# Another order of the fill work in two attention streams of a decoder kernel

### Which function is being tuned?

```python
x = x + segment_attention(layernorm(x))
x = x + cross_attention_0(layernorm(x), ctx, mask)          # stream 1: "cross0", padding mask
x = x + experts(layernorm(x))
x = x + self_attention(layernorm(x))                         # stream 2: "self", causal
x = x + cross_attention_1(layernorm(x), ctx)                 # stream 2: "cross1", causal
x = x + ternary_ffn(layernorm(x))

def attention(q_in, kv_in):                                  # per batch, 16 heads of 8
    q, k, v = project(q_in, kv_in)                           # rotary turn in the cross attentions
    p = softmax(where(mask, q @ k.T * scale, -inf))
    return p @ v                                             # cross: then @ w_out + bias
```

### Which lines change?

In stream 2, `reorder` of a batch goes from the unit-3 slot of the step that issues its `stack` to the unit-2 slot of the next step; `hi`, `mid`, `stack`, `xT` and `proj` each go one unit later, so `ln` stands two units ahead of `xT`; `y_out` goes behind `rows`; `v_order` goes from unit 5 to unit 4. In stream 1, `ln` goes one unit earlier. The list `first` brings the stack of batch 1 ahead of the other batches' transposes and ahead of the values, and puts each `ln` ahead of an earlier batch's `xT`.

```diff
     fill = {step: [] for step in range(NU)}
     if causal:
-        fill[0] += [("mid", 3), ("stack", 3), ("v", 1), ("v_rows", 1)]
-        fill[1] += [("norm1", -1), ("y_back", -1)]
-        fill[2] += [("parts", 1), ("oT", -1), ("y_out", -1), ("ln", 4)]
-        fill[3] += [("rows", 1), ("xT", 4), ("reorder", 3)]
-        fill[4] += [("norm0", 0), ("proj", 4)]
-        fill[5] += [("y", -1), ("hi", 4), ("v_order", 2)]
+        fill[0] += [("hi", 3), ("v", 1), ("v_rows", 1)]
+        fill[1] += [("norm1", -1), ("y_back", -1), ("mid", 3), ("stack", 3)]
+        fill[2] += [("reorder", 2), ("parts", 1), ("oT", -1), ("ln", 4)]
+        fill[3] += [("rows", 1), ("y_out", -1)]
+        fill[4] += [("norm0", 0), ("xT", 4), ("v_order", 2)]
+        fill[5] += [("y", -1), ("proj", 4)]
     else:
         fill[0] += [("mid", 3), ("stack", 3), ("v", 1)]
         fill[1] += [("norm1", -1)]
-        fill[2] += [("oT", -1)]
-        fill[3] += [("parts", 1), ("y", -1), ("ln", 4)]
+        fill[2] += [("oT", -1), ("ln", 4)]
+        fill[3] += [("parts", 1), ("y", -1)]
         fill[4] += [("rows", 1), ("xT", 4)]
         fill[5] += [("norm0", 0)]
         fill[6] += [("proj", 4)]
@@
     first = []
     if own(0):
-        first = [("ln", 0), ("xT", 0), ("proj", 0), ("hi", 0), ("mid", 0), ("stack", 0)]
-        for g in range(1, BATCHES):
-            first += [("ln", g), ("xT", g)]
-            if g == 2:
-                first += [("proj", 1), ("hi", 1)]
-        first += [("v_all", n) for n in range(4)] + [("v_spread", 0), ("mid", 1), ("stack", 1)]
+        first = [("ln", 0), ("ln", 1), ("xT", 0), ("proj", 0), ("ln", 2), ("xT", 1), ("hi", 0), ("mid", 0), ("stack", 0),
+                 ("proj", 1), ("ln", 3), ("xT", 2), ("hi", 1), ("mid", 1), ("stack", 1)]
+        for g in range(3, BATCHES):
+            first += ([("ln", g + 1)] if g + 1 < BATCHES else []) + [("xT", g)]
+        first += [("v_all", n) for n in range(4)] + [("v_spread", 0)]
```

### What does the profiler show before the change?

One profiled execution on the slowest core, in us unless ns is written; L12 is line 12 of the kernel. 1 busy time (PEld: TensorE's weight loads), 2 busy tenths in 40 slices (PEclk: granted clock), 3 DMA queues, 4 the chain that ended last, 5 costly groups with the idle time before them and its releaser, 6 DMA issues. The chain is left out here.

```text
span 1379.9 us, 24102 instructions
## 1 busy us (share of the span) xinstructions
PE 1045.7 (76%) x8519; PEld 633.9 (46%) x8577; DVE 788.9 (57%) x1948; ACT 681.9 (49%) x1427; POOL 395.2 (29%) x498
## 2 busy tenths in 40 slices
PE   3369999998478999639999993337668878993774
PEld 2237777776234444216666662113334434551343
DVE  5646666663266666385666663244455556665575
ACT  1236666666125554537778772315444445552221
POOL 0177777774332210051211224211112222301000
PEclk9989999999679999858999996658887788997877
DMA  4400000000132120130000001243241322210001
GB/s 134 79 0 3 1 0 0 0 1 1 29 51 39 29 44 3 32 91 1 0 0 0 0 1 14 32 60 44 29 55 26 56 36 43 41 16 1 0 0 30
DMA packets 52290, 35.28 MB, mean 26 GB/s; under 512 B 12599, under 2 KB 49644, under 8 KB 52076
## 3 DMA queue, kind: packets, MB, share of 16 engines
q1 hardware_dynamic: 52204, 34.14, 14.7%
HBM read 11.51 MB, written 1.05 MB: 9 GB/s over the span
## 5 line engine op out<-in xcount | busy, mean ns | idle before, releaser
L1205 DVE TENSOR_REDUCE self_peak<-self_scores 128x4 f32<-128x1024 f32 (+1 forms) x96 | 117.1, 1223 | 92.7 <-PE self_scores L1321 91.9
L1114 ACT ACTIVATE self_probs<-self_scores 128x1024 f32<-128x1024 f32 x96 | 98.2, 1023 | 133.1 <-PE self_scores L1352 132.4
L1711 DVE TENSOR_TENSOR moe_h_low<-moe_h,moe_h_high 128x512 fp32r<-128x512 f32 x128 | 88.2, 689 | 75.3 <-ACT moe_h_high L1699 74.8
L570 ACT ACTIVATE seg_probs<-seg_scores,seg_neg_peak 128x80 f32<-128x80 f32 x256 | 80.5, 327 | 81.4 <-DVE seg_neg_peak L631 81.4
L522 POOL TENSOR_TENSOR seg_swapped<-seg_swapped,table 128x256 f32<-128x256 f32 x128 | 100.1, 782 | 63.5 <-DVE seg_swapped L628 63.5
L1205 DVE TENSOR_REDUCE cross_peak<-cross_scores 128x4 f32<-128x1024 f32 x64 | 78.1, 1224 | 52.2 <-PE cross_scores L1317 52.2
L1696 ACT ACTIVATE moe_h<-moe_h,b 128x512 f32<-128x512 f32 x128 | 84.7, 662 | 37.9 <-PE moe_h L1743 32.7
L676 PE MATMUL seg_proj<-seg_xs,seg_w_qkv 128*128 128x256 f32 x256 | 89.0, 434 | 6.5 <-ACT seg_xs L554 5.0
L1114 ACT ACTIVATE cross_probs<-cross_scores 128x1024 f32<-128x1024 f32 x64 | 65.3, 1023 | 57.7 <-PE cross_scores L1349 57.7
L1310 PE MATMUL self_scores<-stack 48*128 48x256 bf16 (+1 forms) x512 | 43.0, 272 | 53.4 <-DVE self_peak L1205 52.0
L1699 ACT ACTIVATE moe_h_high<-moe_h 128x512 fp32r<-128x512 f32 x128 | 76.7, 599 | 4.0
(11 more groups left out here) (396 smaller groups left out, 2493.2 us busy)
## 6 DMA issues: line engine op xcount, KB each, us to landing
stack<-cross_part SPq DMA_DIRECT2D x96, 64.0 KB
self_raw<-self_part SPq DMA_DIRECT2D x96, 64.0 KB
stack<-self_part SPq DMA_DIRECT2D x96, 64.0 KB
moe_raw<-in_L_ffn_W SPq DMA_DIRECT2D x16, 256.0 KB, 3.1
seg_w_qkv<-in_L_attn_W_qkv SPq DMA_DIRECT2D x1, 1536.0 KB
self_v_raw<-self_vT SPq DMA_DIRECT2D x16, 64.0 KB
out<-x SPq DMA_DIRECT2D x1, 1024.0 KB
self_y_raw<-self_oT_own SPq DMA_DIRECT2D x32, 24.0 KB
```

The source lines that it names most:

```text
L570: ins = act.activation(probs[:, r, i, :], scores[n % 2][:, A_KEYS * i:A_KEYS * i + A_KEYS], ACT.Exp, bias=neg_peak[:, r, i:i + 1], accum_o ...
L1114: act.activation(probs[:, u % RING, :], pairs[pair_of["exp", g, n]][:], ACT.Exp, scale=w["scale"])\
L1205: dve.reduce_max(to, heads, AX.X).then_inc(max_free, 1)
L1711: dve.tensor_tensor(h_part[1][:, s % RING, :], h_ps[s % RING][:], h_part[0][:, s % RING, :], ALU.subtract).then_inc(h_low, 1)
```

### How long did it take before?

| | |
|---|---|
| time, median of 3 runs | 1374.84 us (1372.89 to 1376.32) |
| the profiled execution | 1381.65 us, span 1379.9 us |
| mean granted TensorE clock | 0.876 of full speed |
| TensorE busy | 1045.7 us (76%) |
| VectorE busy | 788.9 us (57%) |
| ScalarE busy | 681.9 us (49%) |
| GpSimd busy | 395.2 us (29%) |
| stream 1, first to last use of its scores | about 354 to 572 us of the span |
| stream 2, first `ln` to last exponential | about 840 to 1252 us of the span |

### What was expected?

The prediction saw no engine full in the self steps: a loop through the stack's DMA batch closed each. Gains of 20 (steps), 13 (start) and 7 (layer norm) made 40 us, from 1374.84 to about 1335 us, range 1314 to 1354.

### What happened to the run time?

Faster: a run takes 2.6% less time than it did.

The changed kernel takes 1341.02 us (median of 4 runs, 1337.88 to 1343.01), against 1375.58 us before. The medians differ by 34.6 us; the ratio over the runs is 0.9739, with a 95% interval of 0.9695 to 0.9782.

What follows compares the result with a forecast made beforehand.

Steps and rivals of the forecast that it cites:

- The loop of the self steps: Second stream's self steps: without the copy's wait for its stack's DMAs, 19 us a step, 3.5 us gained in six, about 20.
- The maxima's rows behind the later stack: Self steps: rows still queue behind a stack starting a unit later, may land just ahead of the exponentials; 19, not 16.9 us.
- The slower outcome: All sixteen steps: later stack makes rows land late, 3 us each or 48 us, giving 1383 us; chance of slower 0.05.
- The start of the second stream: Ahead of the steps: stack sent first ends VectorE's 27.43 us wait, but values' transposes still hold TensorE; half counted, 13 us.
- Layer norm two units ahead: Both streams: removes TensorE's waits for normalised rows, at most 13.9 us in the second; 7 us counted with the first.
- Outputs behind the rows: Groups of outputs sent after the maxima's rows: may gain or cost a microsecond a group; nothing in the sum.

### Why was the prediction right, and where it was not?

The prediction was 1335 us, 40 us less than before; measured were 1341.0 us, 34.6 us less, a ratio of 0.9739 (0.9695 to 0.9782).

The main cause of the gain is that two waits for DMAs left the path: the copy into causal order no longer waits for the stack (the twelve DMAs that spread q and k) that was issued in its own step, and the second batch's stack no longer goes out behind the values' DMAs. Moving the copy alone, in the kernel before, took the time down by 1.43% (0.9857, 0.9804 to 0.9911), 19.8 us where before takes 1382.4 us. Putting back the old order of the work ahead of the steps alone, in the changed kernel, cost 18.0 us (1362.2 against 1344.2).

- **The loop of the self steps** (forecast: the copy's wait of 7 us closes a step of 22.77 us; without it 19 us). Right in its mechanism: five copies waited 28.0 us for their DMAs before and none after, and the eight self steps fell from 182.0 to 163.6 us. The size of a step was off: 163.6 / 8 = 20.45 us on average and not 19, as steps around a group of outputs took 22.9 and 24.0 us and rows came late in others. That the term, 18.4 us, came out near the 20 us forecast is in part luck: eight steps gained 2.3 us each where six were counted with 3.5 (22.77 less 19 is 3.8).
- **The maxima's rows behind the later stack** (two small DMAs, for which the exponentials wait; forecast: they may land just ahead of the exponentials, so a step takes 19 us and not the 16.9 of TensorE's work alone). They landed behind them: TensorE waited 16.8 us for them in 10 places, up to 3.2 us. The slower outcome that the forecast named, 3 us in all sixteen steps, thus came in about a third of its size. With the parts, the stack, the transposes and the projection put back by one unit, the wait fell from 18.6 to 4.5 us, the steps without outputs to 16.7 to 18.2 us, all eight to 19.2 us on average, and the kernel to 1325.4 us, 18.8 us under the change. So the 19 us a step that the forecast expected of this change is what it gives without the later stack.
- **The start of the second stream** (forecast: half of the 27.43 us wait, 13 us, since the values' transposes then hold TensorE). Right, and a little small: from the stream's first layer norm to the first rows went from 82.8 to 65.3 us, 17.5 us less, and TensorE did stand 18.6 us for the values.
- **Layer norm two units ahead** (forecast: 7 us over both streams, as TensorE's waits for the normalised rows go). This step failed in the second stream and came in at half its size in all. In the second stream TensorE's wait for the normalised rows stayed at 10.2 us in 8 places whether layer norm was early or put back. Each of those waits, 1.3 us, ends with VectorE's own normalising, which stands in the same entry as the transposes and was not moved ahead of them; the forecast took a wait for the last operation of a chain as a wait for its first. In the first stream the move did shorten the wait, from 22.0 to 17.9 us, and the stream by 3.4 us (219.9 against 216.5 us). Why the two streams differ was not tried apart. In the time of the kernel, 1343.75 us with layer norm put back against 1344.16, 3.4 us are lost in the spread of the runs.
- **Outputs behind the rows** (forecast: a microsecond a group, either way). Mis-sized: with them back ahead of the rows the changed kernel took 1356.6 us, 12.4 us more, or 4 us for each of the three groups. The 16 DMAs take 10.3 us to issue, and the rows stood behind them: TensorE's wait for the rows grew from 18.6 to 38.1 us, and only 9.6 us of waiting for the outputs came off. In the kernel before, with the outputs also ahead, the wait for the rows was 10.6 us, and 21.1 us once the copy alone was moved; so the copy's wait probably hid part of it, and the price of an entry depends on what else is late.

By the two traces, the self steps brought 18.4 us where 20 were forecast, the start 17.7 where 13 were, and the first stream 3.5 and the cross steps 5.3 where layer norm was to bring 7. That is 44.9 us; the profiled execution of after began its first stream 2.4 us later, which leaves the 42.5 us between the spans. For the cross steps the forecast had no gain but that of layer norm; five of them took 105.4 us before, 98.8 us after the change and 102.1 us with the outputs back ahead of the rows, so about half of what they gained came with the outputs.

The prices do not add up: copy 16.9 to 19.8, the order ahead of the steps 18.0, outputs 12.4 and the first stream's layer norm 3.4 us, less 18.8 for the later stack, make 32 to 35 us, and 38.2 were measured for the whole beside them (1382.4 against 1344.2). The copy's price was measured with the old order ahead of the steps and the outputs ahead, the others with the copy moved, so they overlap and help each other; how the remaining 3 to 6 us divide stays open.

The clock went with the waits. In the self steps TensorE was busy 138.53 of 182.0 us at a granted clock of 0.80 before, and 128.40 of 163.6 us at 0.90 after, for the same matmuls; the clock has two levels, 1.2 and 2.4 GHz, and the mean tells how much of the stretch was at the upper one. Of the 18.4 us that these steps lost, 10.1 are less busy time of TensorE and 8.3 less idle time. The Trainium skill, TensorE: Matmul & The Clock Gate, section "What's actually happening", says that the throttled state is the default and that activity releases it; the trace agrees, as the clock rose where the waits of 5 to 7 us a step had gone. That the clock is a follower and no cause of its own was argued from this and not tried apart.

### What carries over to other kernels?

When a consumer waits for a batch of DMAs that its own step issued, move the consumer a whole step back, and leave the issue where it is: here the batch's issue and the work that feeds it also went one unit later, the small DMAs behind the batch came late, and putting that back gained 18.8 us. Ahead of a loop, look for two waits in parallel that an issue order has put one behind the other. Before moving work earlier to shorten a wait, check which operation of the chain ends the wait: in the second stream it was the last one, and moving the first ones changed the wait by nothing, while in the first stream the same move took 3.4 us off.

### What did the runs show of the hardware that was not expected?

Issuing takes a large part of this queue's time. The sixteen DMAs of a group of outputs take 10.34 us to issue (0.65 us each) and the twelve of a stack 8.98 us, in steps of 17 to 24 us; a pair of rows behind them waits for all of that. The Trainium skill, DMA: Bandwidth & Descriptors, section "Issuing engines are not separate DMA queues", says that starting DMAs from several engines only saves the sequencer's time for starting them, which is usually small against the DMA. Here such times add up: with the outputs ahead the rows were held up by 10.3 to 10.4 us of issuing at each of the three groups, and that cost the kernel 12.4 us in all. Issuing the rows from another engine's queue was not tried.

In this kernel a small DMA also landed later behind large ones. In five steps of the changed kernel TensorE could use the rows (two times 12 KB) 2.5 to 5.3 us after their last issue, 4.9 us in the step shown, where the stack (twelve times 64 KB) was issued ahead of them; behind the outputs (sixteen times 24 KB) it was 1.55 us. The same page of the Trainium skill, section "Queues, rings and completion order", says that each DMA engine takes up the descriptors of a queue in the order of its ring; the trace is in line with that, with 4.9 against 1.55 us, but what made the rows land late was not tried apart.
